# Layer norm written back in place, router product moved to GpSimd, last sum kept in SBUF, in a fused attention and expert kernel

## The diff under test

Rows are normalised in place: `xn` is gone, and what read it reads `x_of_row`. The q and k of batch row 1 go the way of the later rows (saved by ScalarE, split by GpSimd), and those of row 2 come at steps 2 and 3. The statistics of all rows are taken ahead of the lead. Each step of the lead turns and hides one row. The hidden layer is evicted twice by ScalarE, as tanh (`rt`) and as it is (`rz`); GpSimd multiplies the two, and the logits are the sum of matmuls of `rz` and of the product. At the end the last batch row's output, as it stands, is loaded into SBUF ahead, VectorE does the last two products and sums, and a plain DMA stores it.

```diff
@@ -43,8 +43,8 @@
 def schedule():
...
-    at = {-10: ("l", 0), -8: ("l", 1), -7: ("q", 2), -6: ("k", 2), -5: ("v", 1), -4: ("l", 2), -3: ("c", 0),
-          0: ("l", 3), ROUTE: ("route", 0)}
+    at = {-11: ("l", 0), -7: ("l", 1), 2: ("q", 2), 3: ("k", 2), -4: ("c", 0), -3: ("l", 2), -2: ("v", 1),
+          1: ("l", 3), ROUTE: ("route", 0)}
@@ -64,7 +64,7 @@
-TASK_NO = {("v", 0): 0}
+TASK_NO = {("q", 1): 0, ("k", 1): 1, ("v", 0): 2}
@@ -73,7 +73,7 @@
-    return (2 * at, 2 * at + 1) if 0 <= at < 4 else (at + 4,) if 4 <= at < 12 else ()
+    return (2, 3) if at == 0 else (at + 3,) if 0 < at <= 12 else ()
@@ -143,7 +143,6 @@
-        xn = sb("xn", [P, 4, T, D])
@@ -153,8 +152,8 @@
-        late = sb("late", [P, 6, S])
-        rt, rh = late[:, 0:2], late[:, 2:6]
+        late = sb("late", [P, 8, S])
+        rt, rz = late[:, 0:4], late[:, 4:8]
@@ -192,7 +191,7 @@
-        th, gated, xe = (xn[:, n].rearrange("p t d -> p (t d)") for n in range(3))
+        th, gated, xe = (late[:, n] for n in (5, 6, 7))
@@ -200,7 +199,7 @@
-        FIRST_Q, FIRST_K, TURN, HIDDEN, BIAS = (0, 2), (1, 5), (3, 4), (5, 6), 6
+        FIRST, TURN, HIDDEN, BIAS = (0, 1), (3, 4), (5, 6), 6
@@ -286,7 +290,7 @@
-                sp.dma_start(xn_rows[b * S:(b + 1) * S, :].rearrange("(t p) d -> p t d", p=P), xn[:, b % 4]
+                sp.dma_start(xn_rows[b * S:(b + 1) * S, :].rearrange("(t p) d -> p t d", p=P), x_of_row(b)
@@ -317,7 +321,7 @@
                 for n in range(2):
-                    sp.wait_ge(split_step, SPLIT_STEPS * b + (5 * n + 5 if b < 2 else SPLIT_STEPS - 1 + n))
+                    sp.wait_ge(split_step, SPLIT_STEPS * b + (5 * n + 5 if b == 0 else SPLIT_STEPS - 1 + n))
@@ -393,14 +397,15 @@
+            store_xn(0)
...
+            for b in range(1, 4):
+                store_xn(b)
...
-            for b in range(2):
-                store_xn(b)
...
-            for b in range(2, 6):
+            for b in range(4, 7):
@@ -412,12 +417,8 @@
                 elif name == "y1" and no + 2 < E:
...
-                if -LEAD <= step < 10 - LEAD:
-                    store_xn(step + LEAD + 6)
-                if step == 3:
-                    store_parts(2)
-                elif step == 4:
-                    fill_stacks(2)
+                if step < 9 - LEAD:
+                    store_xn(step + LEAD + 7)
@@ -433,19 +434,25 @@
-                elif at == 8 and 2 < b + 2 < B:
+                elif at == 8 and b + 2 < B:
...
-                elif at == 9 and 2 < b + 2 < B:
+                elif at == 9 and b + 2 < B:
...
+            last_rows = slice((B - 1) * S, B * S)
+            sp.wait_ge(added, DMA * (5 * B - 1))
+            sp.dma_start(att_sum, out_rows[last_rows, :].rearrange("(t p) d -> p t d", p=P)).then_inc(base_in, DMA)
...
+            sp.wait_ge(last_made, 1)
+            sp.dma_start(out_rows[last_rows, :].rearrange("(t p) d -> p t d", p=P), att).then_inc(last_out, DMA)
+            sp.wait_ge(last_out, DMA)
@@ -455,7 +462,7 @@
                 for t in range(T):
-                    last = nc.tensor.transpose(psum[:, TURN[b % 2], t * P:(t + 1) * P], xn[:, b % 4, t, :], ident)
+                    last = nc.tensor.transpose(psum[:, TURN[b % 2], t * P:(t + 1) * P], x_of_row(b)[:, t, :], ident)
@@ -465,20 +472,22 @@
                 elif b == 1:
...
-                after(pe, rh_made, b - 1)
+                after(pe, rz_made, b - 1)
...
             def logits(g):
...
-                for j in range(4):
-                    last = nc.tensor.matmul(misc[32 * j:32 * j + 32, :], rw2_sb[:], rh[:, j, :], start=True, stop=True)
+                for n, factor in enumerate((rz, rt)):
+                    for j in range(4):
+                        last = nc.tensor.matmul(misc[32 * j:32 * j + 32, :], rw2_sb[:], factor[:, j, :], start=(n == 0),
+                                                stop=(n == 1))
...
-            def first_qk(b):
-                pe.wait_ge(xT_made, b + 1)
-                for n, bank in enumerate((FIRST_Q[b], FIRST_K[b])):
-                    nc.tensor.matmul(psum[:, bank, :], wqk[:, n, :], xT[:, b], start=True, stop=True
+            def first_qk():
+                pe.wait_ge(xT_made, 1)
+                for n, bank in enumerate(FIRST):
+                    nc.tensor.matmul(psum[:, bank, :], wqk[:, n, :], xT[:, 0], start=True, stop=True
@@ -506,8 +515,6 @@
-                if n == 2:
-                    pe.wait_ge(split_step, SPLIT_STEPS + 1)
@@ -561,15 +568,18 @@
-            first_qk(0)
-            turn_row(1)
-            first_qk(1)
-            project_v(TASK_NO["v", 0], 0)
+            first_qk()
...
-            for b in range(2, 6):
-                turn_row(b)
+            turn_row(1)
+            for n in range(2):
+                project_qk(TASK_NO["qk"[n], 1], 1, n)
+            project_v(TASK_NO["v", 0], 0)
+            turn_row(2)
+            hidden_row(0)
+            hidden_row(1)
+            turn_row(3)
@@ -621,8 +631,8 @@
-                    elif j == 1 and step < 10 - LEAD:
-                        turn_row(step + LEAD + 6)
+                    elif j == 1:
+                        turn_row(step + LEAD + 4)
@@ -639,7 +649,7 @@
             def save_qk(no, b, n):
...
-                after(act, split_step, SPLIT_STEPS * (b - 1) + n + 1)
+                after(act, split_step, SPLIT_STEPS * (b - 1) + n + 1 if b > 1 else 0)
@@ -656,18 +666,17 @@
-                after(act, rh_made, b - 1)
-                nc.scalar.activation(rt[:, b % 2], psum[:, HIDDEN[b % 2], :], ACT.Tanh, scale=0.5).then_inc(rt_made, 1)
+                if b >= 4:
+                    act.wait_ge(misc_done, TASK_NO["l", b // 4 - 1] + 1)
+                nc.scalar.activation(rt[:, b % 4], psum[:, HIDDEN[b % 2], :], ACT.Tanh, scale=0.5).then_inc(rt_made, 1)
+                nc.scalar.copy(rz[:, b % 4], psum[:, HIDDEN[b % 2], :]).then_inc(rz_made, 1)
...
             def layer_norm(b):
...
-                if b >= 4:
-                    act.wait_ge(xn_out[b % 4], DMA * (b // 4))
-                    act.wait_ge(xT_done, b - 3)
-                elif b == 1:
+                if b == 1:
...
                 for t in range(T):
-                    last = nc.scalar.activation(xn[:, b % 4, t, :], x_of_row(b)[:, t, :], ACT.Identity,
+                    last = nc.scalar.activation(x_of_row(b)[:, t, :], x_of_row(b)[:, t, :], ACT.Identity,
@@ -679,12 +688,19 @@
+            act.wait_ge(bias_made, 1)
+            save_qk(TASK_NO["q", 1], 1, 0)
+            save_qk(TASK_NO["k", 1], 1, 1)
...
-            for b in range(2, 6):
+            layer_norm(2)
+            save_xT(2)
+            router_tanh(0)
+            layer_norm(3)
+            router_tanh(1)
+            save_xT(3)
+            for b in range(4, 7):
...
-                save_xT(b)
-            layer_norm(6)
@@ -746,6 +762,8 @@
                 for j in range(4):
...
+                    if m == 0:
+                        after_all(act, xn_out, DMA * B // 4)
@@ -757,8 +775,8 @@
-                    if j == 1 and step < 10 - LEAD:
-                        save_xT(step + LEAD + 6)
+                    if j == 1 and step < 0:
+                        save_xT(step + LEAD + 4)
@@ -770,21 +788,12 @@
-            save_att(LAST_TASK, B - 1)
...
-            def hidden(b):
-                dve.wait_ge(rt_made, b + 1)
-                if b >= 4:
-                    dve.wait_ge(misc_done, TASK_NO["l", b // 4 - 1] + 1)
-                nc.vector.scalar_tensor_tensor(rh[:, b % 4], rt[:, b % 2], 1.0, psum[:, HIDDEN[b % 2], :], ALU.add,
-                                               ALU.mult).then_inc(rh_made, 1)
@@ -797,30 +806,26 @@
                 for t in range(T):
-                    last = nc.vector.tensor_scalar(xn[:, b % 4, t, :], x_of_row(b)[:, t, :], rstd[:, b, t:t + 1],
+                    last = nc.vector.tensor_scalar(x_of_row(b)[:, t, :], x_of_row(b)[:, t, :], rstd[:, b, t:t + 1],
...
-            def split_first(b):
...
+            def split_first():
...
@@ -920,14 +925,12 @@
-            statistics(4, 6)
-            split_first(0)
-            statistics(6, 8)
-            split_first(1)
+            statistics(4, 8)
+            split_first()
...
-            statistics(8, 12)
+            statistics(8, B)
@@ -937,18 +940,22 @@
-                    if j == 2:
-                        for b in hidden_rows(step - 1):
-                            hidden(b)
-                    if j == 3 and step < 4 - LEAD:
-                        statistics(step + LEAD + 12, step + LEAD + 13)
...
+            dve.wait_ge(base_in, DMA)
+            nc.vector.tensor_tensor(att_sum, att_sum, bout_bv[:].rearrange("p (a d) -> p a d", a=1)
+                                    .broadcast_to([P, T, D]), ALU.add).then_inc(base_made, 1)
...
+            dve.wait_ge(num_in, DMA * B)
+            dve.wait_ge(rden_in, DMA * B)
+            nc.vector.tensor_tensor(onorm, num, rden_all, ALU.mult).then_inc(norm_made, 1)
+            dve.wait_ge(base_made, 1)
```

(46 more changed lines are left out.)

## The program it belongs to

```python
def fused(x, Wqkv, bqkv, Wout, bout, rw1, rw2, w1, w2, w3):   # x: (16, 512, 128) f32
    xn = (x - mean(x)) / sqrt(var(x) + 1e-5)
    # attention: 16 heads of 8, full softmax over 512 keys
    q, k, v = split(xn @ Wqkv + bqkv)
    q = q * cos + rotate_half(q) * sin;  k likewise     # sin and cos are one table
    attn = softmax(q @ k.T / sqrt(8)) @ v @ Wout + bout
    # experts: 16, each batch row gives each expert its 32 best tokens
    hid = xn @ rw1
    logits = silu(hid) @ rw2                            # (16, 512, 16)
    weights, tokens = top_k(softmax(logits, over tokens), 32)
    y = (silu(xn[tokens] @ w1) * (xn[tokens] @ w2)) @ w3
    return x + attn + scatter_add(tokens, y * weights / sum(weights))
```

## Where the time went without the edit

| what | value |
|---|---|
| time, median of 3 (lowest to highest) | 943.75 us (942.0 to 945.08) |
| profiled execution: its time, its span | 941.55 us, 939.7 us |
| busy over the span | PE 804.7, DVE 746.8, ACT 690.8, POOL 398.8 us |
| busy from 40 to 60 us | PE 4.62, DVE 1.44, ACT 6.60, POOL 0 us; granted clock 0.50 |
| busy from 60 to 120 us | PE 48.5, DVE 47.7, ACT 33.6, POOL 14.1 us |
| busy from 400 to 600 us | PE 191.23, DVE 178.62, ACT 165.26, POOL 98.03 us; granted clock 1.00 |
| one `maximum` on DVE (x1024) | 681 ns |
| one `hidden` on DVE (x16) | 677 ns |

### Its profile

One profiled execution on the slowest core, in us unless ns is written; L12 is line 12 of the kernel. 1 busy time (PEld: TensorE's weight loads), 2 busy tenths in 40 slices (PEclk: granted clock), 3 DMA queues, 4 the chain that ended last, 5 costly groups with the idle time before them and its releaser, 6 DMA issues.

```text
span 939.7 us, 14700 instructions
## 1 busy us (share of the span) xinstructions
PE 804.7 (86%) x5034; PEld 235.9 (25%) x5034; DVE 746.8 (79%) x1307; ACT 690.8 (74%) x1365; POOL 398.8 (42%) x389
## 2 busy tenths in 40 slices
PE   4058878859999999999999999999999999999960
PEld 2022211212222222232223232223223232323210
DVE  6337898949898988898989888898998888898400
ACT  2156466748888787878888888888888888888870
POOL 4402300044817282836454553637283818144131
PEclk9568787979999999999999999999999999999995
DMA  9932153227373737382736363445446554632121
GB/s 258 217 108 57 52 145 126 67 71 153 59 166 62 164 60 158 64 176 50 172 53 166 59 159 57 135 87 141 84 123 117 118 107 117 110 55 27 37 32 36
DMA packets 93884, 98.80 MB, mean 105 GB/s; under 512 B 16421, under 2 KB 82470, under 8 KB 90662
## 3 DMA queue, kind: packets, MB, share of 16 engines
q1 hardware_dynamic: 74098, 85.27, 37.1%
q0 software_dynamic: 19712, 12.59, 10.9%
HBM read 53.78 MB, written 47.19 MB: 107 GB/s over the span
## 4 chain that ended last, share of the span: by engine, by line
PE 67%; DVE 15%; ACT 7%; issue 5%; DMA 4%; SPq 1%; POOL 1%; ACTq 0%; DVEq 0%; POOLq 0%
PE psum L546 22%; PE psum L517 16%; DVE mx L842 8%; PE psum L608 7%; PE psum L534 7%; ACT probsT L753 4%; PE psum L614 4%; PE psum L491 3%; DVE xn L908 2%; PE psum L554 2%; PE psum L469 2%; ACT xn L738 2%; PE psum L496 2%; DMA stack_dram<-split 1%; DMA xn_rows<-xn 1%
## 5 line engine op out<-in xcount | busy, mean ns | idle before, releaser
L842 DVE TENSOR_REDUCE mx<-psum 128x1 f32<-128x512 f32 x1024 | 646.3, 681 | 111.3 <-PE psum L517 109.3
L753 ACT ACTIVATE probsT<-psum 128x512 f32<-128x512 f32 x1024 | 566.9, 599 | 155.4 <-PE psum L534 152.2
L517 PE MATMUL psum<-k_stack,q_stack 48*128 48x512 bf16 x1024 | 327.4, 392 | 33.4 <-DVE mx L842 27.7
L534 PE MATMUL psum<-q_stack,k_stack 50*128 50x512 bf16 x1024 | 323.1, 389 | 3.3 <-ACT probsT L753 3.1
L546 PE MATMUL psum<-probsT,v_ones 128*32 128x512 f32 x2048 | 276.9, 612 | 8.2 <-ACT oT L709 7.3
L517 PEld LDWEIGHTS psum<-k_stack,q_stack 48*128 48x128 bf16 x1024 | 68.6, 94 | 391.6 <-DVE mx L842 359.5
L1018 POOL DMA_INDIRECT lg<-xn_rows,idx_all x64 | 62.7, 980 | 113.3 <-DMA out_dram<-in_L_attn_x_dram 94.8
L1035 POOL DMA_INDIRECT out_dram<-xt,idx_all x64 | 101.3, 1583 | 19.4 <-issue 14.6
L608 PE MATMUL psum<-xn,w 128*128 128x512 f32 x128 | 72.0, 645 | 3.0 <-DVE xn L908 2.3
L534 PEld LDWEIGHTS psum<-q_stack,k_stack 50*128 50x128 bf16 x1024 | 66.0, 94 | 19.4 <-ACT probsT L753 17.6
L994 POOL TENSOR_TENSOR full<-raw,consts 128x512 f32<-128x512 f32 x28 | 37.0, 1395 | 69.4 <-ACT raw L643 69.3
(11 more groups left out here) (98 smaller groups left out, 572.9 us busy)
## 6 DMA issues: line engine op xcount, KB each, us to landing
stack_dram<-split SPq DMA_DIRECT2D x32, 384.0 KB
q_stack<-stack_dram SPq DMA_DIRECT2D x30, 384.0 KB, 6.4
k_stack<-stack_dram SPq DMA_DIRECT2D x30, 384.0 KB, 9.0
stack_dram<-split SPq DMA_DIRECT2D x32, 256.0 KB
o_dram<-oT SPq DMA_DIRECT2D x256, 18.0 KB
stack_dram<-split SPq DMA_DIRECT2D x32, 128.0 KB
xn_rows<-xn SPq DMA_DIRECT2D x16, 256.0 KB, 2.7
out_dram<-in_L_attn_x_dram SPq DMA_DIRECT2D x16, 256.0 KB, 3.3
```

Of the source, the lines that this page charges most:

```text
L517: nc.tensor.matmul(psum[:, SM[n % 3], :], q_stack[rows, b % SLOTS, a, m * P:(m + 1) * P], k_stack[rows, b % SLOTS, a, :], start=True, stop ...
L534: nc.tensor.matmul(psum[:, ST[m % 3], :], k_stack[rows, b % SLOTS, a, i * P:(i + 1) * P], q_stack[rows, b % SLOTS, a, :], start=True, stop ...
L753: nc.scalar.activation(probsT[:, 4 * (step % 3) + j, :], psum[:, ST[m % 3], :], ACT.Exp, scale=SCALE).then_inc(exp_done, 1)
L842: nc.vector.tensor_reduce(mx[:, chunk % 2, at:at + 1], psum[:, SM[n % 3], :], AX_X, ALU.max).then_inc(max_done, 1)
```

## Forecast, written ahead of the run

The prediction took the lead to be bound by its start, not by an engine, and the stage after it by TensorE. Its sum: 943.75 - 22.5 - 6.5 + 3 = 917.75, say 918 us, range 907 to 929.

## Measured

New time over old: 0.9634, so faster.

The kernel after takes 909.82 us (median of 4, 908.36 to 911.66) against 944.41 us for the kernel before run beside it: a ratio of 0.9634, with a 95% interval of 0.9602 to 0.9667, or 34.6 us less. The profiled execution took 908.36 us, with a span of 906.8 us.

The account below looks back on a forecast made before the run.

Parts of the forecast that it names:

- this wait and this consequence: Start of the lead: ScalarE can't normalise row 4 before a store of xn at 49.7 us; TensorE's first scores follow at 55.9.
- the first scores near 34 us: Start of the lead: in place, scores begin near 34 us, when the first stack and row 3 are ready.
- hold the first logits to about 50 us: Lead: GpSimd, from near 22 us, does row 1's split, two spreads and four products, so logits come at about 50 us.
- The ten steps behind the first logits: Lead after the first logits: 27 us of maxima, 6 of top-eight work, some waiting for TensorE, about 43 us in all.
- an exp start at 95 us: End of the lead: first score for exp at about 95 us in place of 117.67, 22.5 us earlier.
- What the new place of q, k and logits gives back: Stage that TensorE bounds: q and k of row 2 and doubled logits cost 3 us.
- the stage that TensorE bounds: After the first score for exp: TensorE is 96% busy, and this stage hardly changes.
- The tail: End of the kernel: one sum of about 0.7 us, a plain store of about 3 and a faster product give 6.5 us.

Follow-up runs that it names:

- run 70: No label of a run: with in-place rows alone (925.44 us), TensorE had run 70 matmuls of the last stage when the clock fell to half.

## Review

### Why the prediction was right, and which terms were mis-sized

**The main cause: rows normalised in place.** In the kernel before, ScalarE waited 22.0 us, until 49.7 us, for a store of xn before it could reuse a buffer, and TensorE turned that row ahead of its first score. With in-place rows alone the kernel took 925.4 us against 943.8, 18.4 of the 34.6 us, and by its trace it was 23.0 of 26.7 us ahead at the 61st of 64 copies of oT, before the last stage. With the four buffers kept and only the stores issued earlier it took 933.6 us, 10.3 us less: the place of the first store in SyncE's queue was part of the cost, and the rest needed the buffers gone. The prediction named this wait and this consequence. It put the first scores near 34 us; they came at 34.9, and at 30.5 and 32.2 in two kernels that run the same program up to there, so that this number came so close is partly luck. The first scores of the kernel before, 55.9 us in the prediction, do start at 55.87; the row at 59.27 us that it points to is the next pair.

**What holds the start now.** The prediction said that GpSimd, with the split of row 1, two spreads and four products, would hold the first logits to about 50 us. They began at 48.85 us, released by the fourth product. That it is GpSimd's queue that sets them shows in four kernels that have it alike: their first scores come between 30.5 and 37.1 us and their first logits between 47.9 and 48.9. With the product put back on VectorE they began at 42.2 us and the first score for exp came 7.2 us earlier. The same queue can hold later logits too: with q and k of row 2 put back in the lead GpSimd's splits stood ahead of a product, the third logits began 8.1 us later and the kernel took 916.2 us instead of 909.8.

**The ten steps behind the first logits: the mis-sized term.** The prediction allowed 43 us, from 27 us of maxima, 6 of top-eight work and about 10 of VectorE's waiting, and so an exp start at 95 us (its own terms, 50 and 43, make 93). The steps took 35.3 us and the first score for exp came at 87.2, 30.4 us earlier than before where 22.5 was forecast. VectorE was busy for 29.2 us, 24.6 of them with maxima and 4.4 with top-eight work, and idle for 6: the third top-eight round (L874 at 87.52 us) falls behind the first score for exp, and the waiting was put 4 us too high. The old lead ran at a mean granted clock of 0.78, after 20 us at 0.50; this stretch ran at 0.98, between the clock's two levels of 1.2 and 2.4 GHz nearly all at the upper one. A hint of what the clock is worth: from the start of the first logits to the first score for exp the kernel after took 38.4 us at a mean of 0.96, and the kernel with the old tail, the same program there, 39.7 us at 0.90. How the 7.7 us divide between clock and order of the work isn't shown.

**What the new place of q, k and logits gives back.** Forecast 3 us; from the first score for exp to the first copy of oT the gain falls from 30.4 to 26.7 us, so 3.7. That stretch took 25.1 us in this trace, 23.6 in the two other kernels that have the same work in it, and 21.3 before, so 3.7 is the upper end. From there to the 61st copy it stays at 26.7: the stage that TensorE bounds didn't change, as forecast. Moving only the router's work and q and k of row 2, on top of in-place rows, took 925.5 us against 925.4: it shortened the lead and lengthened what lies around it. VectorE still split row 1 in that kernel, and the first hidden row waited 2.3 us for what VectorE does behind the split.

**The router's product on GpSimd made none of the gain, and holds the lead.** With the product back on VectorE, one eviction and one factor in the logits the kernel took 907.2 us against 909.8, with overlapping intervals; by its trace it was 6.3 us ahead at the 61st copy of oT and lost 4.1 of these in the last stage at a lower clock. VectorE's 16 products of 677 ns go by the move, 10.8 us, but the product costs GpSimd 1.27 us instead of 0.68, on the queue that holds the logits, and costs ScalarE a second eviction and TensorE a second set of logits matmuls. The prediction gave this move no gain, and was right in that; it did put GpSimd's queue on the path.

**The tail.** Forecast 6.5 us. With the old tail alone the kernel took 917.7 us, so the new one is worth 7.8, and 7.5 by the traces of before and after. Here the sum slipped: its terms (10.7 us become 0.7 and 3, and a product of 1.27 us becomes one of about 0.7) make about 7.5. ScalarE's copy (0.59 us), GpSimd's sum (1.27) and its issue (1.30), with the landing behind it, went for a sum of 0.69 us and an issue by SyncE of 0.41. The last batch row's output as it stood, the base of the last sum, was in SBUF before it was needed: VectorE's bias sum on it started at 885.19 us, ahead of the last copy of oT. The Trainium skill, "DMA: Bandwidth & Descriptors", section "SWDGE vs HWDGE vs iDMA", says that an accumulating DMA can only come from GpSimd and that a plain one belongs to SyncE or ScalarE. The traces agree: the accumulating store is issued by GpSimd and the plain one by SyncE. By that rule it is summing on chip that lets the last store leave GpSimd. From the end of the projection to the end of the span it is 3.75 us instead of 10.7.

**Sum.** Forecast: 22.5 + 6.5 - 3, so 26 us, and 918 us with a range of 907 to 929. By the traces: 30.4 - 3.7 - 1.3 + 7.5 = 32.9 us, the difference of the spans; the 1.3 us are lost between the 61st and the last copy of oT, where the clock was a little lower. The measured 909.8 us lies in the range, near its lower end, and 7.9 us of the difference are the earlier first score for exp. Added up without its two slips the prediction's terms would have given about 915 us.

**What stays open.** In-place rows (18.4 us) and tail (7.8) leave 8.4 us of measured time. By the traces 3.8 us of these are gained before the 61st copy by the rest of the change; turning six rows ahead of the first score instead of four took 908.2 us, so it isn't the turns, which fall in time that TensorE otherwise waits for GpSimd. Row 1's split on GpSimd, the statistics taken ahead and the new order of SyncE's first stores remain, by exclusion: no kernel ran with one of these on top of in-place rows. About 4 us more are no part of the change's work: with in-place rows alone the last stage took 33.7 us, where it took 29.5 in the kernel after, for the same matmuls at a lower clock.

### What to carry to other kernels

Where a buffer is reused only after a store, look for what stands behind that wait in the program order of every engine; working in place, or an earlier place for the store in the queue (10.3 us here, more than half of what in-place rows gave), can free far more than the store's own length. When work leaves a full engine, ask what the receiving engine's queue holds up: the kernel was no slower with the product on VectorE, and on GpSimd the product held the first logits by 6.7 us. Look too at what the held engine does meanwhile: two turns of rows put ahead of the hold cost nothing. And split a gain at several marks of the trace, since a stage that seems shorter can have moved its work ahead and behind, and take several executions, since one trace's marks moved by up to 4.4 us here for the same program.

### What the runs showed of the hardware

The last stage, from the 61st copy of oT to the last, is the same work in all nine kernels, and took 28.2, 29.5, 30.9 or 33.7 to 33.8 us, at mean granted clocks of 1.00, 0.94, 0.89 and 0.80. In the fastest TensorE was busy for 23.0 us and in the slowest for 28.8. VectorE has no maxima left there. With in-place rows alone TensorE had run 70 matmuls, 10.7 us busy of 13.2, at full clock when the clock fell to half; in the kernel before it ran 153, 23.0 us busy of 28.0, without a fall. So the same work met a fall in one kernel and not in another, and why is open. A difference of some 5 us between two kernels can come from here, and a single trace doesn't tell whether a change caused it.

The Trainium skill, "TensorE: Matmul & The Clock Gate", Part 1, names two rates for the array, 1.2 and 2.4 GHz, and says that how busy it has been recently decides between them. The trace agrees on the rates: the 0.80 is a mean of two stretches at 1.00 and two at 0.50. The rule as such isn't tested here.

The clock's record seems to leave out the slow start of an execution. In the trace of the kernel after its first entry is at 32.5 us and the mean ahead of that reads 1.00, but a pair of matmuls at 18.66 us took 2.08 us; in three other kernels with the same program up to there the first entry is at 17.1 to 18.7 us and the same pair, at 18.2 to 18.8 us, took 1.12 to 1.13 us. The lengths of matmuls tell more than the record does in such a place.
